# float32 attention scores on four row tiles, with the transposes of two heads at every odd step

## What was changed

q is no longer split and stacked. Its projection is copied twice, each copy scaled by a column that is zero for every other group of 16 rows, so that 32 rows (two heads) of k can be used whole. The weights of q and k are reordered once ahead of the loop. The scores of four heads are made together at every fourth step, as float32 matmuls over 32 rows each, on four row tiles and into four PSUM banks. The transposes of two heads are issued together at odd steps. The output bank p_o and the bank for the other jobs p_m become one each, and outT is copied in halves. Layers 0 and 1 both get this.

```diff
-    AT = dict(moments=0, aggregate=1, normalise=2, q2=0, k2=1, q3=2, k3=3, inT=4, back0=5, back1=5, q=6, k=7, v=9,
-              heads=9, q0=11, k0=11, q1=13, k1=13, out=15)
+    AT = dict(moments=0, aggregate=1, normalise=2, yT=3, cT=4, q=5, back0=6, back1=7, k=8, v=9, heads=10, out=12)
...
-        high = {k: sb(k + "_high", [P, DT, S], F32R) for k in "qk"}
-        low = {k: sb(k + "_low", [P, DT, S], F32R) for k in "qk"}
-        stacked = {k: sb(k + "_stacked", [P, H // 2, S], F32R) for k in "qk"}
+        q_of = [[sb(f"q{i}_half{a}", [P, DT, S]) for a in range(2)] for i in range(2)]
+        kT = [sb(f"kT{i}", [P, DT, S]) for i in range(2)]
+        own_half = sb("own_half", [P, 2])
...
-        p_s = [ps(f"scores{i}") for i in range(2)]
+        p_s = [ps(f"scores{i}") for i in range(QUAD)]
         p_t = [ps(f"probsT_ps{i}") for i in range(2)]
-        p_o = [ps(f"out{i}") for i in range(2)]
-        p_m = [ps(f"misc{i}") for i in range(2)]
+        p_o = ps("out")
+        p_m = ps("misc")
...
-                def stack(k, g, job, b, n):
-                    bank = 0 if k == "q" else 1
-                    read(pe, k, n)
-                    bank_free(pe, job, b)
-                    for i, pair in enumerate((2 * g, 2 * g + 1)):
-                        m, r = divmod(pair, P // PAIR)
-                        for half, kind in ((high[k], "high"), (low[k], "low")):
-                            last = pe.matmul(p_m[bank][:, i * S:(i + 1) * S], pick[k, kind][:, r, :], half[:, m, :],
-                                             start=kind == "high", stop=kind == "low")
-                    last.then_inc(bank_filled[bank], 1)
...
-                def scores_of_two(b, par, h):
...
+                def scores_of_quad(b, par, h):
+
+                    if h == 0:
+                        read(pe, "q", b - 1)
+                        read(pe, "k", b - 1)
+                    if h or not fixed(b) or b:
+
                         pe.wait_ge(max_done, b * H + h)
+                    m, a = divmod(h // QUAD, 2)
                     for t in range(QT):
                         at, keys = SPAN[t]
-                        for i in range(2):
-                            r = i * STACK
-                            last = pe.matmul(p_s[i][:, at:at + keys], stacked["q"][r:r + STACK, h // 2, t * P:(t + 1) * P],
-                                             stacked["k"][r:r + STACK, h // 2, 0:keys], start=True, stop=True)
+                        for r in range(QUAD):
+                            rows = slice(r * PAIR, (r + 1) * PAIR)
+                            last = pe.matmul(p_s[r][:, at:at + keys], q_of[par][a][rows, m, t * P:(t + 1) * P],
+                                             kT[par][rows, m, 0:keys], start=True, stop=True)
                             if t == QT - 1:
                                 last.then_inc(scores_done, 1)
...
                     for h in slots(last):
-                        if h < H and h % 2 == 0:
-                            scores_of_two(b, par, h)
-                        if unit := lagged(b, par, h, LAG_T, first, last):
-                            transpose_probs(unit)
+                        if h < H and h % QUAD == 0:
+                            scores_of_quad(b, par, h)
+                        for lag in (LAG_T + 1, LAG_T) if h % 2 else ():
+                            if unit := lagged(b, par, h, lag, first, last):
+                                transpose_probs(unit)
...
+                def copy_q(b, par):
+
+                    filled(act, "q", b)
+                    for a in range(2):
+                        last = act.activation(q_of[par][a][:], two_of(), ACT.Copy, scale=own_half[:, a:a + 1])
+                    last.then_inc(bank_read, 1)
...
+                def copy_outT(b, g):
+
+                    o, half = divmod(g, 2)
+                    act.wait_ge(pv_done, b * GROUPS + g + 1)
                     if not fixed(b) or b >= 1:
                         filled(act, f"back{o}", b)
-                    act.activation(outT[o][:].rearrange("p g s -> p (g s)"), p_o[o][:], ACT.Copy).then_inc(outT_done, 1)
+                    act.activation(outT[o][:, half, :], p_o[:, half * S:(half + 1) * S], ACT.Copy).then_inc(outT_done, 1)
...
+                def copy_k(b, par):
+
+                    filled(dve, "k", b)
+                    dve.tensor_copy(kT[par][:], two_of()).then_inc(bank_read, 1)
```

More of the change, by code:

```diff
@@ L165, in attention @@
     GROUPS, OCTETS = H // 4, H // 8
-    AT = dict(moments=0, aggregate=1, normalise=2, q2=0, k2=1, q3=2, k3=3, inT=4, back0=5, back1=5, q=6, k=7, v=9,
-              heads=9, q0=11, k0=11, q1=13, k1=13, out=15)
-    ORDER = (["q2", "q3", "yT", "back1", "q", "v", "q0", "q1", "out"],
-             ["k2", "k3", "cT", "back0", "k", "heads", "k0", "k1"])
-    OWN = ("q2", "q3", "k2", "k3")
+    AT = dict(moments=0, aggregate=1, normalise=2, yT=3, cT=4, q=5, back0=6, back1=7, k=8, v=9, heads=10, out=12)
+    ORDER = [job for job in AT if job not in ("moments", "aggregate", "normalise")]
     LATE = ("out", "heads", "back0", "back1")
@@ L236, in attention @@
         x_complete = sem("x_complete")
-        picks_zeroed = sem("picks_zeroed")
-        picked = sem("picked")
+        halves_added = sem("halves_added")
+        halves_marked = sem("halves_marked")
+        w_ordered = sem("w_ordered")
         stats_done = sem("stats_done")
@@ L244, in attention @@
         y_kept = sem("y_kept")
-        bank_filled = [sem(f"bank_filled{i}") for i in range(2)]
-        bank_read = [sem(f"bank_read{i}") for i in range(2)]
-        high_done = {k: sem(k + "_high_done") for k in "qk"}
+        bank_filled = sem("bank_filled")
+        bank_read = sem("bank_read")
         scores_done = sem("scores_done")
@@ L258, in attention, with jobs @@
         x_stored = [sem(f"x_stored{i}") for i in range(2)]
-        def jobs(bank, b):
-            return [j for j in ORDER[bank] if (0 <= b < B if j in OWN else 1 <= b if j in LATE else b < B - 1)]
+        def jobs(b):
+            return [j for j in ORDER if (1 <= b if j in LATE else b < B - 1)]
         def ahead(job, b):
-            bank = 0 if job in ORDER[0] else 1
             if fixed(b):
-                return bank, sum(len(jobs(bank, n)) for n in range(-1, b)) + jobs(bank, b).index(job)
-            n = len(ORDER[bank])
-            return bank, b * n + (len(jobs(bank, -1)) + len(jobs(bank, 0)) - n + ORDER[bank].index(job))
+                return sum(len(jobs(n)) for n in range(-1, b)) + jobs(b).index(job)
+            n = len(ORDER)
+            return b * n + (len(jobs(-1)) + len(jobs(0)) - n + ORDER.index(job))
         def filled(eng, job, b):
-            bank, n = ahead(job, b)
-            eng.wait_ge(bank_filled[bank], n + 1)
+            eng.wait_ge(bank_filled, ahead(job, b) + 1)
         def read(eng, job, b):
-            bank, n = ahead(job, b)
-            eng.wait_ge(bank_read[bank], n + 1)
+            eng.wait_ge(bank_read, ahead(job, b) + 1)
         def bank_free(pe, job, b):
-            bank, n = ahead(job, b)
+            n = ahead(job, b)
             if not fixed(n) or n:
-                pe.wait_ge(bank_read[bank], n)
+                pe.wait_ge(bank_read, n)
         def copied(eng, b, h):
@@ L310, in due @@
         def due(h, first, last):
-            return [job for job, at in AT.items() if at == h and not (first if job in LATE else last and job not in OWN)]
+            return [job for job, at in AT.items() if at == h and not (first if job in LATE else last)]
         def group_at(b, h, first):
@@ L322, in x_of, with two_of @@
             return sh.x[:, bass.ds(n * QT + t, 1), :].rearrange("p o c -> p (o c)")
-        def two_of(bank):
-            return p_m[bank][:].rearrange("p (c s) -> p c s", c=2)
+        def two_of():
+            return p_m[:].rearrange("p (c s) -> p c s", c=2)
         def slots(last):
@@ L427, in _, with transpose_in @@
             def _(pe):
[L428 to L433, removed]
-                        bank_free(pe, job, b)
[L435 to L438, removed]
-                        last.then_inc(bank_filled[bank], 1)
+                def transpose_in(job, b, half, par):
+                    if job == "yT":
+                        pe.wait_ge(y_done, b + 2)
+                        src = y_in
+                    else:
+                        pe.wait_ge(loaded_in[par], (half + 1) * 16 * LOADS)
+                        src = ctx_in[par]
+                    bank_free(pe, job, b)
+                    for t in range(QT):
+                        for c in range(DT):
+                            last = pe.transpose(p_m[:, c * S + t * P:c * S + (t + 1) * P],
+                                                src[:, t, c * P:(c + 1) * P], sh.ident[:])
+                    last.then_inc(bank_filled, 1)
                 def project(job, b):
-                    bank, src, srcT = (0, "yT", yT) if job == "q" else (1, "cT", cT)
```

(101 more changed lines are left out.)

67 lines of the change are left out of this document (19 added, 48 removed).

## The computation

```python
def attention(x, ctx, bias, Wq, Wk, Wv, Wo):        # per layer, all float32
    q, k, v = split(x_norm @ Wq.T), split(ctx @ Wk.T), split(ctx @ Wv.T)   # (32, 16, 256, 16)
    scores = einsum('bhqd,bhkd->bhqk', q, k) / sqrt(16)
    scores = scores + causal_mask        # layer 0;  scores + bias in layer 1
    p = softmax(scores, axis=-1)
    o = einsum('bhqk,bhkd->bhqd', p, v)
    return x + o.transpose(0, 2, 1, 3).reshape(B, S, D) @ Wo.T
```

## Baseline

| what | value |
|---|---|
| median of 3 runs | 4256.4 us (4253.06 to 4260.6) |
| the profiled execution, its time / its span | 4265.31 / 4263.6 us |
| PE busy | 3389.8 us (80%) |
| DVE busy | 2811.3 us (66%) |
| ACT busy | 2157.3 us (51%) |
| mean granted TensorE clock | 0.885 of full speed |

### Its profile

One profiled execution on the slowest core, in us unless ns is written; L12 is line 12 of the kernel. 1 busy time (PEld: TensorE's weight loads), 2 busy tenths in 40 slices (PEclk: granted clock), 3 DMA queues, 4 the chain that ended last, 5 costly groups with the idle time before them and its releaser, 6 DMA issues. The chain is left out here.

```text
span 4263.6 us, 85121 instructions
## 1 busy us (share of the span) xinstructions
PE 3389.8 (80%) x24298; PEld 2771.9 (65%) x24299; DVE 2811.3 (66%) x9877; ACT 2157.3 (51%) x4547; POOL 805.0 (19%) x949
## 2 busy tenths in 40 slices
PE   8888988986611699978888888886888884699991
PEld 6676766765500588856666666664777773488881
DVE  6766767777887544367777777776777756644445
ACT  5666666666500455556666666665433343344440
POOL 0000000002300311010000000001333322555550
PEclk9999999997555799989999999998999975699996
DMA  1000000000100223054444444443000012222227
GB/s 41 15 20 15 20 15 16 20 11 26 57 0 0 101 92 99 30 157 142 147 140 143 141 146 141 146 140 110 11 21 15 19 57 81 76 73 73 74 74 262
DMA packets 265627, 316.29 MB, mean 74 GB/s; under 512 B 20640, under 2 KB 241696, under 8 KB 264992
## 3 DMA queue, kind: packets, MB, share of 16 engines
q1 hardware_dynamic: 237584, 251.24, 18.6%
q0 software_dynamic: 19200, 52.45, 4.0%
q10 hardware_dynamic: 8592, 10.09, 0.7%
HBM read 252.24 MB, written 61.47 MB: 74 GB/s over the span
## 5 line engine op out<-in xcount | busy, mean ns | idle before, releaser
L610 ACT ACTIVATE att_probs<-att_probs,att_negmax 128x256 f32<-128x256 f32 (+1 forms) x2048 | 849.8, 473 | 625.2 <-DVE att_negmax L776 625.0
L537 PE MATMUL att_probsT_ps<-ident,att_probs 128*128 128x128 f32 x3584 | 584.7, 289 | 147.9 <-DVE att_probsT L787 81.5
L537 PEld LDWEIGHTS att_probsT_ps<-ident,att_probs 128*128 128x128 f32 x3584 | 402.2, 144 | 249.2 <-issue 65.8
L1779 DVE TENSOR_TENSOR ffn_hT_low<-ffn_h,ffn_hT_high 128x512 fp32r<-128x512 f32 x256 | 200.8, 788 | 327.9 <-ACT ffn_hT_high L1698 327.9
L1693 ACT ACTIVATE ffn_h<-ffn_h_ps,ffn_b 128x512 f32<-128x512 f32 x256 | 176.4, 689 | 439.1 <-PE ffn_h_ps L1640 438.8
L776 DVE CUSTOM_DVE_ANT_0 att_probs<-att_scores,att_bias 128x256 f32<-128x256 f32 x1024 | 374.5, 420 | 20.7 <-issue 20.5
L1651 PE MATMUL ffn_o_ps<-ffn_w_high,ffn_hT_high 128*128 128x256 f32 x1024 | 298.5, 292 | 84.5 <-DVE ffn_hT_low L1779 69.4
L398 POOL TENSOR_TENSOR att_vareps<-att_meanvar,eps 128x2 f32<-128x2 f32 x64 | 12.3, 192 | 1809.5 <-DVE att_meanvar L697 1809.5
L787 DVE COPY att_probsT<-att_probsT_ps 128x384 f32<-128x384 f32 (+1 forms) x512 | 316.6, 618 | 9.6 <-DVE att_stats L693 7.1
L776 DVE CUSTOM_DVE_ANT_0 att_probs<-att_scores,att_mask 128x128 f32<-128x128 f32 (+1 forms) x1024 | 307.2, 353 | 19.1 <-issue 19.0
L521 PE MATMUL att_scores<-att_k_stacked,att_q_stacked 64*128 64x256 f32 (+1 forms) x2048 | 258.0, 331 | 52.5 <-DVE att_negmax L776 52.3
(11 more groups left out here) (284 smaller groups left out, 8594.1 us busy)
## 6 DMA issues: line engine op xcount, KB each, us to landing
att_bias<-in_fside_Bx16xSxS SPq DMA_DIRECT2D x512, 256.0 KB, 2.8
att_ctx<-in_ctx SPq DMA_DIRECT2D x64, 256.0 KB, 3.0
ffn_raw_w<-in_L_ffn_w SPq DMA_DIRECT2D x16, 1024.0 KB, 6.6
combine_row<-rows_out SPq DMA_DIRECT2D x32, 512.0 KB, 10.9
x_res<-in_x SPq DMA_DIRECT2D x32, 256.0 KB, 2.9
rows_in<-L0rows_z SPq DMA_DIRECT2D x32, 256.0 KB, 2.1
rows_out<-ffn_o SPq DMA_DIRECT2D x16, 512.0 KB, 3.6
x_kept<-x_res SPq DMA_DIRECT2D x32, 256.0 KB, 2.9
```

What stands on the lines that cost most here:

```text
L537: last = pe.transpose(p_t[h % 2][:, to:to + P], probs[:, h % RING, at:at + P], sh.ident[:])
L610: last = act.activation(out, out, ACT.Exp, bias=negmax[:, h % RING, t:t + 1], scale=-1.0)
L1779: dve.tensor_tensor(hT["low"][:, f % HRING, :], h[:, f % 2, :], hT["high"][:, f % HRING, :].bitcast(F32), ALU.subtract).then_inc(h_low, 1)
```

## Expected

TensorE, the busiest engine, was taken as the limit: 2.6 us kept there, plus about 2 from lighter VectorE, less about 2 for the single bank, net 2.6 us x 64 = 166 us, giving 4095 us (3960 to 4240).

## Timing with the edit

New time over old: 1.0301, so slower.

The changed kernel takes 4386.6 us (median of 4 runs, 4383.29 to 4388.84) against 4258.5 us before, measured beside it (4253.06 to 4262.22). The ratio is 1.0301, with a 95% interval of 1.0283 to 1.0319: it is slower by 128 us.

What follows compares the result with a forecast made beforehand.

Steps and rivals of the forecast that it cites:

- The work taken off TensorE: In each attention batch, 32 selection matmuls removed save 3.8 us; costlier scores take back 1.2, leaving 2.6 us.
- The four groups of scores: Scores of four heads as 16 float32 records: four quads at 5.2 us against 4.0 us, 1.2 us more per batch.
- That this work bounds the kernel: In 64 attention batches TensorE is busiest, 174.55 of 200 us, so net time saved there shortens each batch.
- The relief from a lighter VectorE: VectorE's load falls about 3.5 us per batch, shortening TensorE's waits for maxima and transposed copies by about 2 us.
- The single bank: At even steps 6 and 10 TensorE must wait until q and v have been read, about 2 us together per batch.
- The clock: Granted clock of 0.97 quoted for the attention before the change; no term for a change in it.
- the reordering of the weights: Reordering ahead of the loops was put at a few us, once.

## Afterwards

### Why the prediction was wrong

I had predicted 4095 us (3960 to 4240), from a net gain of 2.6 us for each of 64 batches; measured were 4386.6 us, 128 us more than the 4258.5 us before.

**The main cause.** TensorE's freed time turned into waiting, and in every batch its clock fell to half in the long wait or soon behind it. The waiting is why nothing was gained, and the fall of the clock is most of the loss. The proof of the second is work that nobody needs: eight extra matmul records (1.9 us) put into the long wait of every batch but the last made the changed kernel 77 us faster (4309.5 us) and raised the granted clock from 0.91 and 0.92 in the two attentions to 0.98 and 0.99. The same records at a step without waits made it 73 us slower (4459.3 us) and left the clock at 0.92. With the fall mostly prevented, the kernel is still 52 us slower than before, so the clock isn't all of it.

**The work taken off TensorE: about right in size.** I had 3.8 us of selection matmuls less, the ones that laid copies of q and k out on the rows of the array (the stacking). The four groups of scores take 1.08 us each until the next instruction starts, 4.3 us of a batch, against eight times 0.43, or 3.4 us, before: 0.9 us more, where I had estimated 1.2. In the changed kernel with the other jobs moved to other steps, where the clock mostly held, TensorE's busy time in a batch of layer 1 is indeed 3.09 us less than before.

**That this work bounds the kernel: wrong, and this is the step that failed.** I took TensorE as the limit because it was busy for 87% of the time, and counted 2.6 us of work taken off it as 2.6 us of each batch. With those steps moved, the period of layer 1 (the time from one batch to the next) is 34.97 us with 27.55 us of TensorE work; before it was 34.96 us with 30.64. Three microseconds less work left the period where it was. The waits fit a pace that comes from a chain through three engines: scores, maxima, exponentials, transposes, their copies, and the other jobs, of which each waits for a copy of the last; the stacking then lay in the gaps of that chain and cost little. That the chain sets the pace is argued from the waits; no run isolates it.

**The relief from a lighter VectorE: it hardly came.** I had counted 2 us. The wait for maxima (0.9 us of a batch in layer 1) went away, but the wait for copies of transposed probabilities rose from 2.8 to 3.4 us: a relief of 0.3 us. At the start of a batch VectorE takes two heads' maxima, the residual add and the moments before it copies the transposed probabilities of head 14, and the stacking that used to fill TensorE's time there is gone: TensorE stood idle for 2.9 us.

**The single bank: right in kind, too small.** I had put the cost of one bank for all other jobs at 2 us, for the waits on q and v. These two came to that: 1.36 us of a batch in layer 1 for the two copies of q and 0.66 for v. Three more weren't in the sum: 0.78 for cT (0.48 before), 0.66 until y is normalised, 0.16 for the heads. All together grew from 0.5 to 3.6 us. The Trainium skill, "TensorEngine Tiling (Array Packing)", section "Gotcha 1: PSUM Pressure", says that row tiles write to different PSUM banks. The change has just that: four banks for the scores, taken from the output and from the other jobs. No run here has two row tiles on one bank.

**The clock: missing from the sum.** I quoted a clock of 0.97 and kept it for the kernel after. The time at the lower of its two levels rose from 2.32 and 2.59 us of a batch in the two layers to 5.87 and 5.46. In layer 1, the changed kernel and the one with the steps moved have the same instructions and nearly the same idle time (7.25 and 7.42 us of a batch). The second has 1.64 us at the lower level in place of 5.46, 1.41 us less busy time and a period shorter by 1.24 us.

**What stays open.** What decides when the clock falls: idle time alone doesn't. With steps moved and extra records together the kernel took 4308.4 us. Its layer 0 was faster than before the change (31.30 us down to 30.86); in its layer 1 the clock held in ten of 25 batches and fell once or twice in each of the other 15, with the same waits of about 1 us in all. A kernel with the new operands but two banks for the other jobs was idle for only 3.06 us of a batch in layer 0 and still spent 5.19 us at the lower clock. Nor is it known where the loss beyond the clock comes from (52 us with the extra records, 36 us with the steps moved): 32 batches of each layer at the differences of the periods give some 20 of the 52 us and 2 of the 36. The first scores start 5.9 us later than before, and the reordering of the weights isn't the reason, since the kernel with two banks reorders them too and starts at 23.8 us. And how the growth of the waits divides between the single bank and the coarser grain of four heads wasn't separated: the kernel with two banks for the other jobs (4260.4 us, no faster than before) waits there for 0.4 us of a batch in place of 3.6, but also scores in twos and had more work on TensorE. The pairing of the transposes is cleared: without it the kernel took 4419.4 us, 33 us more.

### What to carry to other kernels

An engine that is busy for 87% of the time need not be the limit: before counting removed work as time, see whether it lay in a gap in front of a wait that will simply grow. When work leaves TensorE, look at which waits it leaves bare, and read the granted clock behind them, since a fallen clock makes everything behind it slower. A banked buffer that is taken from one queue to widen another can add a wait to every job of the first, and this must be summed job by job.

### What the runs showed of the hardware that was not expected

- Useless work can pay: 1.9 us of matmuls for each batch brought 77 us at a step where TensorE waited 2.9 us, and cost 73 us at a step without a wait.
- In the changed kernel the clock fell to half in or behind the wait of 2.9 to 3.1 us in 25 of 25 batches of layer 1, within the wait itself in ten of them. A second wait, of 0.3 to 1.2 us, followed about 1 to 2 us behind it. With this second wait moved away, the same long wait had a fall at its end or behind it in ten of 25 batches, and in the batch shown the records behind it ran at full speed (1.07 us for the product with v).
- The same two waits, 0.97 and 0.78 us, stood before a projection at full speed (1.99 us) in one batch and at a lower one (2.97 us) in the next batch of the same execution.
- Float32 matmuls of 32 rows overlap on row tiles: 16 records, of 413 ns each in the mean, took 1.15 us on four tiles, 8 records on two tiles 1.13 us. Both have four records for each tile, and leaving two tiles empty gave nothing back.
